# A gated cross-attention and feed-forward block on one core: where the attention's first key weights and context pieces are split

## The chip, the cores and the metric

The kernel runs on one core of a Trainium2 chip. The metric is the device time of one execution in microseconds (us). The engines are TensorE (PE; PEld is its weight load), VectorE (DVE), ScalarE (ACT), GpSimd (POOL) and SyncE (SP), which issues most DMA transfers.

## What is computed

The reference is a two-layer block over x of shape (8, 224, 512), T = 1792 rows: a gated depooling layer, a gated ReLU feed-forward layer, a gated cross-attention and a gated quantised feed-forward layer. What matters here is the cross-attention, cut to its core:

```
q = split_heads(layernorm(x) @ Wq) * 64 ** -0.5          # 16 heads of 64
k, v = split(context @ Wkv)                               # context (8, 750, 1024)
k, v = concat(null_key, k), concat(null_value, v)         # 751 keys
out = softmax(q @ k.T) @ v @ Wout                         # then a layer norm and the gate
```

## The kernel before

All products are float32 made of three products of halves: each operand is rounded to a high half (ACT, a copy into the rounded type) and the rest is its low half (DVE, a subtraction); `three` issues high x high, high x low and low x high (lines 134 to 136). Phases follow one another, with a barrier of all engines between them.

The second phase, `phase_ffn_queries`, runs the first feed-forward over 7 blocks of 256 rows (k = 0 to 6) and then the queries over 7 blocks (k = 7 to 13). A block of queries is 8 tiles (g = 0 to 7) of 128 x 256; they are counted through as e = 0 to 55, so that the last block holds tiles 48 to 55. PE makes tile e in one of four banks of PSUM (it needs the copy of tile e - 4), ACT copies and scales it into one of four stage buffers (line 803; it waits for the store of tile e - 4, `q_kept`), and SP stores it to `qT` in HBM (line 743). After tile 3 of a block PE transposes the rows of the next block; ACT's `hi` copies (line 774) follow tiles 4 and 5, and DVE makes their low halves. SP's order in a block is: a load of x three blocks ahead, in the last block `kv.first` (the attention's first six loads: key weights 1 MB, four context pieces of 376 KB, value weights 1 MB), then the 8 stores. `kv.first` waits for the last transposes, since its buffers lie over the rows.

The third phase, `phase_attention`, has a unit for each of 4 groups of heads and 8 batches. Keys and values of a unit come from 10 projection groups on PE (0 and 1: keys of the first 376 context rows; 2 to 4: values; 5 and 6: keys of the second half; 7 to 9: values), each in one of two banks that ACT and DVE evacuate. Before the loop stands the first unit's part: ACT and DVE split the key weights (step K) and context pieces 0 to 3 (c0 to c3), then the value weights (V) and pieces 4 to 7 (C4 to C7), and then evacuate groups 0 to 9. SP loads two null keys and a null value, then pieces 4 to 7, each after the split of the piece that was in its buffer, the first queries, and the next unit's pieces. DVE turns the null key and value into halves between c3 and V.

Of the kernel before, what the change touches and what calls it, by code (L numbers as in the profile page):

```python
# [637 lines left out]
def phase_ffn_queries(nc, psum, ident, tg, w1, wq, x, y, hh, x1_out, x_in, kv, d):  # L638
# [12 lines left out]
    with Mem(nc, "p2") as m:  # L651
# [48 lines left out]
        with nc.Block() as block:  # L700
            @block.sync
            def _(sp):
                def load_x(k):

                    sp.dma_start(x[:, k % 3], rows("x1", k) if k < CN else rows("x2", k - CN)).then_inc(x_in[k % 3], 16)

                sp.dma_start(b1[:, :], d["b1_cols"]).then_inc(b_in, 16)
                sp.dma_start(b2b[:, :], d["b2"].partition_broadcast(P)).then_inc(b_in, 16)
                for j in range(NI0 // IW):
                    src = d["w2"][P * IW * j:P * IW * (j + 1), :]  # L710
                    sp.dma_start(part(w2raw, j), src.rearrange("(k p) n -> p k n", p=P)).then_inc(w_in[j], 16)
                sp.dma_start(sq[:, :, :].rearrange("p a b -> p (a b)"), slab("w_q", 0)).then_inc(q_in, 16)
                sp.wait_ge(x1_out, 16 * NC * NT)
                load_x(2)
                for t in range(NS + LEAD + 4):
                    if second_slab(t):
                        j = (t - 10) // 4
                        sp.wait_ge(q_out, j + 1)
                        sp.dma_start(slab("wdq", j), st[:, :, :].rearrange("p a b -> p (a b)")).then_inc(q_stored, 16)
                        if j + 1 < NQ:  # L720
                            sp.dma_start(sq[:, :, :].rearrange("p a b -> p (a b)"), slab("w_q", j + 1)).then_inc(q_in, 16)
                    if t % NI0 == LEAD + 2 and t > NI0:
                        c = t // NI0 - 1
                        sp.wait_ge(x_new, CT * c + CT)
                        sp.dma_start(rows("x2", c), x[:, c % 3]).then_inc(x2_out, 16)
                        sp.wait_ge(x2_out, 16 * c + 16)
                        load_x(c + 3)
                    if t == NS - NI0 + NI0 // 2:
                        for j in range(2):
                            sp.wait_ge(h_ready, t)  # L730
                            sp.dma_start(wq_part(wqraw, j), wq_part(d["wq"].rearrange("(k p) n -> p k n", p=P), j)
                                         ).then_inc(wq_in[j], 16)
                for k in range(CN, 2 * CN):
                    if k + 3 < 2 * CN:
                        sp.wait_ge(y_ready, CT * k + CT)
                        load_x(k + 3)
                    if k == 2 * CN - 1:
                        sp.wait_ge(tr_ready, 2 * CT * CN)
                        kv.first(sp)
                    for g in range(NG):  # L740
                        e = (k - CN) * NG + g
                        sp.wait_ge(q_done, e + 1)
                        sp.dma_start(d["qT"][P * g:P * (g + 1), CW * (k - CN):CW * (k - CN + 1)], stage[:, e % RG, :]
                                     ).then_inc(q_kept[e % RG], 16)
                for i in range(RG):
                    sp.wait_ge(q_kept[i], 16 * CN * NG // RG)
                sp.wait_ge(q_stored, 16 * NQ)
# [17 lines left out]
            def _(act):  # L765
# [31 lines left out]
                for k in range(CN, 2 * CN):  # L797
                    for g in range(NG):
                        e = (k - CN) * NG + g
                        act.wait_ge(q_ready, e + 1)  # L800
                        if e >= RG:
                            act.wait_ge(q_kept[e % RG], 16 * (e // RG))
                        a(stage[:, e % RG, :], psum[:, BANKS[e % RG], 0:CW], ACT.Copy, scale=DH ** -0.5).then_inc(q_done, 1)
                        if g in (4, 5) and k + 1 < 2 * CN:
                            hi(k + 1, g - 4)

            @block.vector
            def _(dve):
# [103 lines left out]
                for k in range(CN, 2 * CN):  # L912
                    if k == CN:
                        for n in range(CT):
                            close(CN - 1, n)
                    if k + 1 < 2 * CN:
                        for n in range(CT):
                            row_stats(k + 1, n)
                        aggregate(k + 1)
                        for n in range(CT):  # L920
                            normalise(k + 1, n)
                        for n in range(CT):
                            lo(k + 1, n)

            @block.tensor
            def _(pe):
# [62 lines left out]
class KvLanding:  # L989
# [3 lines left out]
    GW = 4 * DH  # L993
    HW = 376
    LO = M - HW

    def __init__(self, m, d):
        self.d = d
        self.weights = m.sb("wland", [P, 2, KC, self.GW])
        self.context = m.sb("land", [P, 4, 2, self.HW])  # L1000
        self.w_in, self.c_in = [m.sem("wk_in"), m.sem("wv_in")], [m.sem(f"c_in{i}") for i in range(4)]

    def load_weights(self, sp, g, i):

# [30 lines left out]
def phase_attention(nc, psum, ident, kv, d):  # L1035
# [9 lines left out]
    NU = NG * B  # L1045
    with Mem(nc, "p4") as m:
        wland, land, w_in, c_in = kv.weights, kv.context, kv.w_in, kv.c_in
        wh, wl = m.sb("wh", [P, 2, KC, GW], F32R), m.sb("wl", [P, 2, KC, GW], F32R)
        ch, cl = m.sb("ch", [P, 2, KC, HW], F32R), m.sb("cl", [P, 2, KC, HW], F32R)
        kt_ = m.sb("kt", [P, 2, HG, MP], F32R)  # L1050
        v_ = m.sb("v", [P, 2, 6, HG, 2 * DH], F32R)
        q32 = m.sb("q32", [P, HG, S])
        qh, ql = m.sb("qh", [P, 2, HG, S], F32R), m.sb("ql", [P, 2, HG, S], F32R)
        p = m.sb("p", [TT, 4, MP])
        pt = m.sb("pt", [P, 4, 2, 2, S], F32R)
        tmp = m.sb("tmp", [DH, 2 * S])
        both = m.sb("both", [DH, 2 * S])
        ao = m.sb("ao", [P, 2, 2, S])
        negm, rsum, rinv = m.sb("negm", [TT, 4]), m.sb("rsum", [TT, 4]), m.sb("rinv", [TT, 4])
        hold = m.sb("hold", [TT, 4])  # L1060
        nk, nkh = m.sb("nk", [P, 2]), m.sb("nkh", [P, 2], F32R)
        nv, nvr = m.sb("nv", [1, DH]), m.sb("nvr", [1, HG, 2 * DH], F32R)

        s = m.sem
        w_hi, w_lo = s("w_hi"), s("w_lo")
        c_hi, c_lo = s("c_hi"), s("c_lo")
        q_in, q_hi, q_lo = s("q_in"), s("q_hi"), s("q_lo")
        null_in, null_own, null_row = s("null_in"), s("null_own"), s("null_row")
        sc_ready, mx_done, exp_done = s("sc_ready"), s("mx_done"), s("exp_done")
# [48 lines left out]
        with nc.Block() as block:  # L1118
# [72 lines left out]
            def _(act):  # L1191
                def split(step, u, par, wgroup):
# [6 lines left out]
                    elif step == "Q":  # L1199
                        act.wait_ge(q_in, u * 32 + 64)  # L1200
                        nc.scalar.activation(qh[:, 1 - par], q32[:, :, :], ACT.Copy).then_inc(q_hi, 1)
                    else:
                        w, j = u + (1 if step[0] == "C" else 2), int(step[1])
                        act.wait_ge(c_in[j % 4], w * 32 + (j // 4) * 16 + 16)
                        rows_free(act, u, j)
                        nc.scalar.activation(ch[:, j // 4, 2 * (j % 4):2 * (j % 4) + 2, :], land[:, j % 4], ACT.Copy  # L1206
                                             ).then_inc(c_hi, 1)

                def project(u, par, i):

# [35 lines left out]
                            nc.scalar.activation(tmp[:, :], psum[DH:P, 5, 0:2 * S], ACT.Copy).then_inc(at_hi, 1)  # L1246

                act.sem_inc(exp_done, 2)
                for step in ("K", "c0", "c1", "c2", "c3"):
                    split(step, -2, 1, 0)  # L1250
                for step in ("V", "C4", "C5", "C6", "C7"):
                    split(step, -1, 1, 0)
                for i in range(NP):
# [7 lines left out]
            def _(dve):  # L1261
                v = nc.vector

                def split(step, u, par, wgroup):
# [8 lines left out]
                    else:  # L1273
                        w, j = u + (1 if step[0] == "C" else 2), int(step[1])
                        dve.wait_ge(c_hi, w * 8 + j + 1)
                        at = (slice(None), j // 4, slice(2 * (j % 4), 2 * (j % 4) + 2))
                        v.tensor_tensor(cl[at], land[:, j % 4], f(ch[at]), ALU.subtract).then_inc(c_lo, 1)  # L1277

                def project(u, par, i):
                    kind, half, j = group(i)  # L1280
# [46 lines left out]
                            v.tensor_tensor(ao[DH * (h % 2):DH * (h % 2 + 1), par, h // 2, :], both[:, 0:S],  # L1327
                                            both[:, S:2 * S], ALU.add).then_inc(ao_ready, 1)

                dve.sem_inc(c_lo, 4)  # L1330
                dve.sem_inc(at_done, 2)
                dve.sem_inc(ao_ready, 1)
                dve.sem_inc(pj_lo, 2)
                for i in range(4):
                    dve.sem_inc(ao_out[i], 16)
                for step in ("K", "c0", "c1", "c2", "c3"):
                    split(step, -2, 1, 0)

                null = Chain(dve, null_own)
                null.n = 1  # L1340
# [24 lines left out]
            def _(pe):  # L1365
                def project(u, i, wgroup):
# [7 lines left out]
                    for kt in range(KC):  # L1374
                        first, last = kt == 0, kt == KC - 1
                        if kind == "k":
                            c0, c1 = (0, HW) if half == 0 else (HW - LO, HW)
                            cols = slice(P * j, P * (j + 1))
                            ins = three(nc, psum[:, 6 + i % 2, 0:c1 - c0], wh[:, 0, kt, cols], wl[:, 0, kt, cols],
                                        ch[:, half, kt, c0:c1], cl[:, half, kt, c0:c1], first, last)  # L1380
                        else:
                            c0 = ROWS * j - half * LO
                            ins = three(nc, psum[0:ROWS, 6 + i % 2, 0:GW],
                                        ch[:, half, kt, c0:c0 + ROWS], cl[:, half, kt, c0:c0 + ROWS],
                                        wh[:, 1, kt, :], wl[:, 1, kt, :], first, last)
                    ins.then_inc(pj_ready, 1)

# [744 lines left out]
```

## Time and profile before

| | us |
|---|---|
| median of 3 runs (lowest to highest) | 2736.86 (2734.95 to 2737.97) |
| the profiled execution, its own time | 2734.4 |
| its span in the trace | 2732.6 |
| PE busy | 2534.3 (93%) |
| DVE busy | 1785.2 (65%) |
| ACT busy | 1353.7 (50%) |

The span runs from the first to the last instruction in the trace; the execution's own time also holds what lies around it. All times in the rows are us from the span's start. A row of a timeline gives start, duration, engine, line of the kernel, operation, what is written and read, the count of instructions merged, and in brackets how long the engine had been idle before and what ended that. SPq and ACTq are the DMA issues of SP and ACT.

### The profile page before, as it was taken

How to read it: one execution, taken by the hardware profiler on the slowest of the kernel's cores; microseconds unless marked ns; L12 is line 12 of the kernel's file. 1: busy time of each engine (PE TensorE's matmuls, PEld its weight loads, DVE VectorE, ACT ScalarE, POOL GpSimd, SP SyncE). 2: the span in 40 equal slices, each digit the busy share in tenths (PEclk: the TensorE clock that was granted, in tenths of full speed). 3: DMA queues.
4: the chain of work that ended last, by engine and by line, in shares of the span. 5: the costliest groups of instructions: out<-in, count | busy, mean ns of one | idle time of the engine just before them, and what ended most of it. 6: DMA issues, size and time to landing. Idle time of an engine off the chain costs nothing. (4 is left out here: it accounts for less than half of the span.)

```text
span 2732.6 us, 46143 instructions
## 1 busy us (share of the span) xinstructions
PE 2534.3 (93%) x16218; PEld 2365.5 (87%) x16218; DVE 1785.2 (65%) x2929; ACT 1353.7 (50%) x2357; POOL 430.8 (16%) x730
## 2 busy tenths in 40 slices
PE   5899999979999999999999999999999597999179
PEld 4688889979999999999999999999999475989167
DVE  9777875247667776676766776767667474258832
ACT  5421112335555555555655555655555345368732
POOL 3110100001111111111111111111111173011000
PEclk8899999989999999999999999999999798999689
DMA  6512233452222232222233222222221161012411
GB/s 196 184 65 93 76 99 115 132 155 73 80 75 73 82 110 75 75 74 81 84 95 85 75 74 75 81 82 78 74 75 52 46 184 50 27 67 86 169 39 54
DMA packets 177680, 243.57 MB, mean 89 GB/s; under 512 B 11659, under 2 KB 143755, under 8 KB 177540
## 3 DMA queue, kind: packets, MB, share of 16 engines
q1 hardware_dynamic: 176260, 234.41, 28.5%
q10 hardware_dynamic: 1280, 7.35, 0.7%
q8 instruction: 81, 1.33, 0.2%
q14 instruction: 59, 0.48, 0.1%
HBM read 195.57 MB, written 46.14 MB: 88 GB/s over the span
## 5 line engine op out<-in xcount | busy, mean ns | idle before, releaser
L134 PE MATMUL psum<-p_wh,p_ch 128*125 128x256 f32 x1536 | 442.0, 288 | 0.9 <-DVE p_kt L1286 0.9
L136 PE MATMUL psum<-p_wh,p_cl 128*125 128x256 f32 x1536 | 431.2, 281 | 0.0
L135 PE MATMUL psum<-p_wl,p_ch 128*125 128x256 f32 x1536 | 431.1, 281 | 0.0
L1234 ACT ACTIVATE p_p<-psum,p_negm 112x751 f32<-112x751 f32 x256 | 224.9, 884 | 313.8 <-DVE p_negm L1305 313.8
L134 PE MATMUL psum<-p_ch,p_wh 128*128 128x374 f32 (+1 forms) x1024 | 344.6, 337 | 16.0 <-DVE p_cl L1277 16.0
L136 PE MATMUL psum<-p_ch,p_wl 128*128 128x374 f32 (+1 forms) x1024 | 343.2, 335 | 0.0
L135 PE MATMUL psum<-p_cl,p_wh 128*128 128x374 f32 (+1 forms) x1024 | 343.0, 335 | 0.0
L134 PEld LDWEIGHTS psum<-p_wh,p_ch 128*125 128x125 f32 x1536 | 285.4, 186 | 1.1 <-DVE p_kt L1286 1.1
L135 PEld LDWEIGHTS psum<-p_wl,p_ch 128*125 128x125 f32 x1536 | 285.8, 186 | 0.0
L136 PEld LDWEIGHTS psum<-p_wh,p_cl 128*125 128x125 f32 x1536 | 285.2, 186 | 0.0
L1286 DVE TENSOR_TENSOR p_kt<-psum,p_kt 64x376 fp32r<-64x376 f32 (+1 forms) x256 | 140.2, 548 | 210.7 <-ACT p_kt L1217 208.9
L1177 POOL TENSOR_TENSOR p_hold<-p_rinv 112x1 f32<-112x1 f32 x256 | 50.0, 195 | 1333.3 <-DVE p_rinv L1312 1333.3
L1277 DVE TENSOR_TENSOR p_cl<-kv_land,p_ch 128x752 fp32r<-128x752 f32 x256 | 236.8, 938 | 6.3
L1317 DVE TENSOR_TENSOR p_pt<-psum,p_pt 125x448 fp32r<-125x448 f32 (+1 forms) x384 | 226.9, 618 | 13.3 <-ACT p_pt L1242 9.7
L1178 POOL TENSOR_SCALAR p_p<-p_p,p_rinv 112x751 f32<-112x751 f32 x256 | 233.8, 913 | 0.0
L1305 DVE TENSOR_REDUCE p_negm<-psum 112x1 f32<-112x751 f32 x256 | 227.5, 928 | 9.4 <-issue 7.8
L1217 ACT ACTIVATE p_kt<-psum 64x376 fp32r<-64x376 f32 (+1 forms) x256 | 122.5, 479 | 180.4 <-PE psum L136 178.8
L1206 ACT ACTIVATE p_ch<-kv_land 128x752 fp32r<-128x752 f32 x256 | 208.4, 831 | 3.4 <-DMA kv_land<-in_ctx_t 3.4
L1417 PE MATMUL psum<-all_ident,p_p 112*125 112x112 f32 (+1 forms) x1536 | 203.2, 268 | 5.3 <-POOL p_p L1178 4.7
L134 PEld LDWEIGHTS psum<-p_ch,p_wh 128*128 128x128 f32 x1024 | 193.0, 188 | 16.2 <-issue 16.2
L1242 ACT ACTIVATE p_pt<-psum 125x448 fp32r<-125x448 f32 (+1 forms) x384 | 196.0, 547 | 10.1 <-PE psum L1417 5.0
L1417 PEld LDWEIGHTS psum<-all_ident,p_p 112*125 112x125 f32 (+1 forms) x1536 | 191.8, 175 | 9.6 <-POOL p_p L1178 4.9
(264 smaller groups left out, 5836.4 us busy)
## 6 DMA issues: line engine op xcount, KB each, us to landing
kv_land<-in_ctx_t SPq DMA_DIRECT2D x256, 376.0 KB, 3.3
p_q<-scratch_qT SPq DMA_DIRECT2D x64, 224.0 KB, 3.7
p_sq<-in_w_q SPq DMA_DIRECT2D x24, 384.0 KB, 3.6
scratch_wdq<-p_st SPq DMA_DIRECT2D x24, 384.0 KB, 2.6
kv_wland<-in_wkv SPq DMA_DIRECT2D x8, 1024.0 KB, 9.0
p_ctxn<-in_ctx SPq DMA_DIRECT2D x8, 896.0 KB, 9.2
kv_x<-scratch_x SPq DMA_DIRECT2D x14, 512.0 KB, 3.7
scratch_qT<-p_stage SPq DMA_DIRECT2D x56, 128.0 KB, 1.7
```

The costliest lines, as they stand in the source:

```text
L134: nc.tensor.matmul(out, a_hi, b_hi, start=first, stop=False)
L135: nc.tensor.matmul(out, a_hi, b_lo, start=False, stop=False)
L136: return nc.tensor.matmul(out, a_lo, b_hi, start=False, stop=last)
L1178: nc.gpsimd.tensor_scalar(p[:, n % 4, 0:MK], p[:, n % 4, 0:MK], rinv[:, n % 4:n % 4 + 1], 1.0, ALU.mult, ALU.mult).then_inc(norm_done, 1)
L1206: nc.scalar.activation(ch[:, j // 4, 2 * (j % 4):2 * (j % 4) + 2, :], land[:, j % 4], ACT.Copy).then_inc(c_hi, 1)
L1234: nc.scalar.activation(p[:, n % 4, 0:MK], psum[0:TT, 2 * i:2 * i + 2, :].rearrange("p a n -> p (a n)")[:, 0:MK], ACT.Exp, bias=negm[:, n % ...
L1242: nc.scalar.activation(half_of_p(rows, h, c, 0), turned(rows, c), ACT.Copy).then_inc(at_hi, 1)
L1277: v.tensor_tensor(cl[at], land[:, j % 4], f(ch[at]), ALU.subtract).then_inc(c_lo, 1)
L1286: ins = v.tensor_tensor(kt_[DH:P, 1 - par, 2 * j + e, t0:t1], bank[DH * e:DH * (e + 1), 0:t1 - t0], f(kt_[0:DH, 1 - par, 2 * j + e, t0:t1] ...
L1305: v.tensor_reduce(negm[:, n % 4:n % 4 + 1], psum[0:TT, 2 * i:2 * i + 2, :].rearrange("p a n -> p (a n)")[:, 0:MK], AX.X, ALU.max, negate=T ...
L1317: v.tensor_tensor(half_of_p(rows, h, c, 1), turned(rows, c), f(half_of_p(rows, h, c, 0)), ALU.subtract).then_inc(at_done, 1)
L1417: ins = nc.tensor.transpose(psum[0:rows, 4 + c % 2, at:at + TT], p[:, (2 * h + i) % 4, r0:r0 + rows], ident[0:TT, 0:TT])
```

## The change

The stores of the queries move from SP to ACT, each right behind the copy that it stores, with a wait for that copy. In the last block ACT also rounds the key weights (after tile 50) and context pieces 0 to 3 (after tiles 51 to 54), with waits for their loads, and DVE makes their low halves at the end of its part of the phase. Their tiles and semaphores are set up in `KvLanding`, at addresses above 64 KB that the query weights take, over memory of the second phase that is free by then; the attention lays its other tiles around them, and the two context halves become two tiles. The same splits leave the start of the attention.

```diff
@@ phase_ffn_queries, sync
-                    for g in range(NG):
-                        e = (k - CN) * NG + g
-                        sp.wait_ge(q_done, e + 1)
-                        sp.dma_start(d["qT"][P * g:P * (g + 1), CW * (k - CN):CW * (k - CN + 1)], stage[:, e % RG, :]
-                                     ).then_inc(q_kept[e % RG], 16)
@@ phase_ffn_queries, scalar
                         a(stage[:, e % RG, :], psum[:, BANKS[e % RG], 0:CW], ACT.Copy, scale=DH ** -0.5).then_inc(q_done, 1)
+                        act.wait_ge(q_done, e + 1)
+                        act.dma_start(d["qT"][P * g:P * (g + 1), CW * (k - CN):CW * (k - CN + 1)], stage[:, e % RG, :]
+                                      ).then_inc(q_kept[e % RG], 16)
                         if g in (4, 5) and k + 1 < 2 * CN:
                             hi(k + 1, g - 4)
+                        if g == 2 and k + 1 == 2 * CN:
+                            act.wait_ge(kv.w_in[0], 16)
+                            a(kv.wh[:, 0], kv.weights[:, 0], ACT.Copy).then_inc(kv.w_hi, 1)
+                        if 3 <= g <= 6 and k + 1 == 2 * CN:
+                            act.wait_ge(kv.c_in[g - 3], 16)
+                            a(kv.piece(kv.ch, g - 3), kv.context[:, g - 3], ACT.Copy).then_inc(kv.c_hi, 1)
@@ phase_ffn_queries, vector (at its end)
+                dve.sem_inc(kv.c_lo, 4)
+                dve.wait_ge(kv.w_hi, 1)
+                v.tensor_tensor(kv.wl[:, 0], kv.weights[:, 0], f(kv.wh[:, 0]), ALU.subtract).then_inc(kv.w_lo, 1)
+                for j in range(4):
+                    dve.wait_ge(kv.c_hi, j + 1)
+                    v.tensor_tensor(kv.piece(kv.cl, j), kv.context[:, j], f(kv.piece(kv.ch, j)), ALU.subtract
+                                    ).then_inc(kv.c_lo, 1)
@@ KvLanding
+        _, self.wh, self.wl, self.ch, self.cl = m.passing(
+            ("under", [P, self.UNDER], F32), ("wh", [P, 2, KC, self.GW], F32R), ("wl", [P, 2, KC, self.GW], F32R),
+            ("ch", [P, KC, self.HW], F32R), ("cl", [P, KC, self.HW], F32R))
...
+    def piece(self, tile, j):
+        return tile[:, 2 * j:2 * j + 2, :]
@@ phase_attention
-        ch, cl = m.sb("ch", [P, 2, KC, HW], F32R), m.sb("cl", [P, 2, KC, HW], F32R)
+        ch, cl = [kv.ch, m.sb("ch1", [P, KC, HW], F32R)], [kv.cl, m.sb("cl1", [P, KC, HW], F32R)]
...
@@ phase_attention, scalar and vector, before the loop
-                for step in ("K", "c0", "c1", "c2", "c3"):
-                    split(step, -2, 1, 0)
```

## Rows read from the trace of the kernel before

**Rows 1.** The page's first line.
```profile
span 2732.6 us, 46143 instructions
```
**Rows 2.** The timeline of PE from 529 to 605 us.
```profile
530.99 1.04 PE L933 MATMUL psum<-all_ident,kv_y 128*128 128x128 f32 x8
...
549.01 0.28 PE L136 MATMUL psum<-p_yh,w_ql 128*128 128x256 f32 x1
565.29 0.65 PE L134 MATMUL psum<-p_ch,p_wh 128*128 128x376 f32 x1 [16.00 <-DVE p_cl L1277]
...
575.47 0.28 PE L134 MATMUL psum<-p_wh,p_ch 128*125 128x256 f32 x1
```
**Rows 3.** Stretches: length, busy PE, PEld, DVE, ACT, POOL; clock, DMA share, GB/s.
```profile
549.30:552.60 3.30, 0.00 (x0) 0.00 (x0) 0.00 (x0) 0.00 (x0) 0.00 (x0) 0.95 0.85 281
...
565.30:575.50 10.20, 10.20 (x49) 10.20 (x50) 7.66 (x13) 4.29 (x6) 0.00 (x0) 0.80 1.00 304
```
**Rows 4.** The timeline of ACT from 533 to 572 us.
```profile
533.77 0.59 ACT L774 ACTIVATE p_yh<-psum 128x512 fp32r<-128x512 f32 x1
...
542.13 0.38 ACT L803 ACTIVATE p_stage<-psum 128x256 f32<-128x256 f32 x1 [1.06 <-PE psum L136]
...
552.64 1.34 ACT L803 ACTIVATE p_stage<-psum 128x256 f32<-128x256 f32 x4 [8.69 <-DMA scratch_qT<-p_stage]
557.55 1.91 ACT L1198 ACTIVATE p_wh<-kv_wland 128x2048 fp32r<-128x2048 f32 x1 [3.57 <-PEq L90]
559.37 2.97 ACT L1206 ACTIVATE p_ch<-kv_land 128x752 fp32r<-128x752 f32 x4
...
565.79 0.83 ACT L1206 ACTIVATE p_ch<-kv_land 128x752 fp32r<-128x752 f32 x1 [1.65 <-DMA kv_land<-in_ctx_t]
...
570.07 0.83 ACT L1206 ACTIVATE p_ch<-kv_land 128x752 fp32r<-128x752 f32 x1 [0.53 <-DMA kv_land<-in_ctx_t]
571.53 0.97 ACT L1217 ACTIVATE p_kt<-psum 64x376 fp32r<-64x376 f32 x2 [0.63 <-PE psum L136]
```
**Rows 5.** The timeline of SP's DMA issues from 538 to 566 us.
```profile
538.60 0.43 SPq L1006 DMA_DIRECT2D kv_wland<-in_wkv  x1
...
542.16 3.58 SPq L743 DMA_DIRECT2D scratch_qT<-p_stage  x1
...
558.84 0.43 SPq L1151 DMA_DIRECT2D p_nv<-in_null_kv  x1
562.66 2.92 SPq L1012 DMA_DIRECT2D kv_land<-in_ctx_t  x4
```
**Rows 6.** The timeline of DVE from 559 to 573 us.
```profile
559.49 2.29 DVE L1269 TENSOR_TENSOR p_wl<-kv_wland,p_wh 128x2048 fp32r<-128x2048 f32 x1 [22.96 <-ACT p_wh L1198]
561.70 3.49 DVE L1277 TENSOR_TENSOR p_cl<-kv_land,p_ch 128x752 fp32r<-128x752 f32 x4
...
566.25 2.27 DVE L1269 TENSOR_TENSOR p_wl<-kv_wland,p_wh 128x2048 fp32r<-128x2048 f32 x1
...
572.53 1.11 DVE L1286 TENSOR_TENSOR p_kt<-psum,p_kt 64x376 fp32r<-64x376 f32 x2 [0.60 <-ACT p_kt L1217]
```
**Rows 7.** The query stores' line: issue min/median/max in ns, starts; landing.
```profile
L743 SPq DMA_DIRECT2D scratch_qT<-p_stage x56: 332/333/3581, 468.0 to 554.4; - x56
...
DMA to landing us min/median/max: 1.7/1.7/10.4
```
**Rows 8.** The first key weights (the load issued at 538.6): landing.
```profile
DMA to landing us min/median/max: 5.6/5.6/5.6
```
**Rows 9.** DMA issues on ACT, by line: count, ns min/median/max, starts.
```profile
L1831 ACTq DMA_DIRECT2D scratch_upT<-all_y_all x8: 343/343/412, 2433.3 to 2501.5; - x8
L368 ACTq DMA_DIRECT2D p_uh<-p_bh x2: 594/612/630, 25.2 to 25.9; - x2
```
**Rows 10.** DMA issues by line: KB each, median us to landing.
```profile
p_v<-p_nvr SPq DMA_DIRECT2D x2, 2.0 KB, 4.7
```
**Rows 11.** All waits of PE from 605 to 2132 us: total, times, longest.
```profile
PE psum L1402 <- issue: 3.0, 2, 1.6
```

More of the change, by code:

```diff
@@ L995 @@
     LO = M - HW
+    UNDER = 2 * KD * FF0
+    HOME = 4 * KC * GW + 2 * KC * HW
     def __init__(self, m, d):
@@ L1001, in __init__ @@
         self.w_in, self.c_in = [m.sem("wk_in"), m.sem("wv_in")], [m.sem(f"c_in{i}") for i in range(4)]
+        _, self.wh, self.wl, self.ch, self.cl = m.passing(
+            ("under", [P, self.UNDER], F32), ("wh", [P, 2, KC, self.GW], F32R), ("wl", [P, 2, KC, self.GW], F32R),
+            ("ch", [P, KC, self.HW], F32R), ("cl", [P, KC, self.HW], F32R))
+        self.w_hi, self.w_lo, self.c_hi, self.c_lo = m.sem("w_hi"), m.sem("w_lo"), m.sem("c_hi"), m.sem("c_lo")
+    def piece(self, tile, j):
+        return tile[:, 2 * j:2 * j + 2, :]
     def load_weights(self, sp, g, i):
@@ L1047, in phase_attention @@
         wland, land, w_in, c_in = kv.weights, kv.context, kv.w_in, kv.c_in
-        wh, wl = m.sb("wh", [P, 2, KC, GW], F32R), m.sb("wl", [P, 2, KC, GW], F32R)
-        ch, cl = m.sb("ch", [P, 2, KC, HW], F32R), m.sb("cl", [P, 2, KC, HW], F32R)
         kt_ = m.sb("kt", [P, 2, HG, MP], F32R)
         v_ = m.sb("v", [P, 2, 6, HG, 2 * DH], F32R)
+        pt = m.sb("pt", [P, 4, 2, 2, S], F32R)
+        nvr, nv = m.sb("nvr", [1, HG, 2 * DH], F32R), m.sb("nv", [1, DH])
+        m.sb("rest", [P, kv.UNDER - (2 * HG * MP + 2 * 6 * HG * 2 * DH + 2 * 4 * 2 * S + 2 * HG * DH + DH)])
+        m.sb("home", [P, kv.HOME])
+        wh, wl = kv.wh, kv.wl
+        ch, cl = [kv.ch, m.sb("ch1", [P, KC, HW], F32R)], [kv.cl, m.sb("cl1", [P, KC, HW], F32R)]
         q32 = m.sb("q32", [P, HG, S])
@@ L1054, in phase_attention @@
         p = m.sb("p", [TT, 4, MP])
-        pt = m.sb("pt", [P, 4, 2, 2, S], F32R)
         tmp = m.sb("tmp", [DH, 2 * S])
@@ L1061, in phase_attention @@
         nk, nkh = m.sb("nk", [P, 2]), m.sb("nkh", [P, 2], F32R)
-        nv, nvr = m.sb("nv", [1, DH]), m.sb("nvr", [1, HG, 2 * DH], F32R)
         s = m.sem
-        w_hi, w_lo = s("w_hi"), s("w_lo")
-        c_hi, c_lo = s("c_hi"), s("c_lo")
+        w_hi, w_lo = kv.w_hi, kv.w_lo
+        c_hi, c_lo = kv.c_hi, kv.c_lo
         q_in, q_hi, q_lo = s("q_in"), s("q_hi"), s("q_lo")
@@ L1205, in split @@
                         rows_free(act, u, j)
-                        nc.scalar.activation(ch[:, j // 4, 2 * (j % 4):2 * (j % 4) + 2, :], land[:, j % 4], ACT.Copy
-                                             ).then_inc(c_hi, 1)
+                        nc.scalar.activation(kv.piece(ch[j // 4], j % 4), land[:, j % 4], ACT.Copy).then_inc(c_hi, 1)
                 def project(u, par, i):
@@ L1275, in split @@
                         dve.wait_ge(c_hi, w * 8 + j + 1)
-                        at = (slice(None), j // 4, slice(2 * (j % 4), 2 * (j % 4) + 2))
-                        v.tensor_tensor(cl[at], land[:, j % 4], f(ch[at]), ALU.subtract).then_inc(c_lo, 1)
+                        v.tensor_tensor(kv.piece(cl[j // 4], j % 4), land[:, j % 4], f(kv.piece(ch[j // 4], j % 4)),
+                                        ALU.subtract).then_inc(c_lo, 1)
                 def project(u, par, i):
@@ L1328, in unit @@
                                             both[:, S:2 * S], ALU.add).then_inc(ao_ready, 1)
-                dve.sem_inc(c_lo, 4)
                 dve.sem_inc(at_done, 2)
@@ L1335, in _ @@
                     dve.sem_inc(ao_out[i], 16)
-                for step in ("K", "c0", "c1", "c2", "c3"):
-                    split(step, -2, 1, 0)
                 null = Chain(dve, null_own)
@@ L1379, in project @@
                             ins = three(nc, psum[:, 6 + i % 2, 0:c1 - c0], wh[:, 0, kt, cols], wl[:, 0, kt, cols],
-                                        ch[:, half, kt, c0:c1], cl[:, half, kt, c0:c1], first, last)
+                                        ch[half][:, kt, c0:c1], cl[half][:, kt, c0:c1], first, last)
                         else:
@@ L1383, in project @@
                             ins = three(nc, psum[0:ROWS, 6 + i % 2, 0:GW],
-                                        ch[:, half, kt, c0:c0 + ROWS], cl[:, half, kt, c0:c0 + ROWS],
+                                        ch[half][:, kt, c0:c0 + ROWS], cl[half][:, kt, c0:c0 + ROWS],
                                         wh[:, 1, kt, :], wl[:, 1, kt, :], first, last)
```

## The prediction

> **What bounds the kernel now.** The page comes first: one core, a span of 2732.6 us [rows 1], TensorE (PE) busy for 93% of it, so only a place where PE stands still can give time back. The timeline of PE around the seam between the query stage and the attention shows one: its last query product starts at 549.01, and the first key product starts at 565.29 after 16.00 us of idle, ended by the VectorE line that makes the low half of a context piece [rows 2]. From there PE runs without a gap to 575.47, where the third projection group (the first values, from here "group 2") starts. The table of stretches says what the gap does to the clock: granted 0.95 in the first 3.3 us of it, a mean of 0.80 in the first 10 us after it [rows 3].
>
> ScalarE's (ACT) timeline splits the gap in three [rows 4]. First, from 549 to 552.64 ACT stands before the evacuation of query tile 52, idle for 8.69 us since tile 51, and what ends it is a landing of a query store. SyncE's (SP) queue says why [rows 5]: the first attention loads, six of them and 3.5 MB, were issued from 538.60 on, and the store of tile 48, whose stage buffer tile 52 needs, stood behind them in the same queue. Its issue alone took 3.58 us (332 ns is the least of 56) and it landed 10.4 us after issue (the median is 1.7) [rows 7]. Second, from 552.64 the last four tiles are copied (1.34 us), the last store is issued at 554.4 and lands 1.7 later, 556.1, and the phases change: ACT's first attention work starts at 557.55, 1.45 after that landing. Third, from 557.55 ACT rounds the key weights (1.91) and four context pieces (2.97 together) while VectorE (DVE) follows with 2.29 and 3.49 [rows 4, 6], which ends PE's wait. The data of this third part had landed by 552.64 at the latest.
>
> **The change, part by part.** *Stores go to ACT.* 56 DMA issues leave SP and stand on ACT, each behind a wait for the copy that ACT has just made. The same 128 KB store costs SP 332 ns to issue; ACT's own issues in this trace take 343 ns for a large transfer and 594 to 630 for tiny ones [rows 7, 9]. I take 0.34, being the one with the same many rows, and keep 0.6 as the dear end. With 0.05 for the wait (my estimate; the copies' own spacing leaves no more) a tile costs ACT 0.38 + 0.05 + 0.34 = 0.77, against a period of 0.38 + 1.06 = 1.44 at which PE delivers [rows 4]. The two copies of the next block's rows, 0.59 each [rows 4], stand behind tiles 4 and 5 of a block: 0.77 + 0.59 = 1.36 is still under 1.44, and the second is done 1.44 + 0.77 + 0.59 = 2.80 after tile 4 was ready, while PE starts the next block at 4.32. So 1.5 is left for DVE's one instruction. PE's cover is four banks, 4.32 us of lag. Cost on PE: nothing.
>
> *SP runs ahead.* Without the stores, SP's only wait before the first attention loads is for the last transposes, which end at 530.99 + 1.04 = 532.03 [rows 2]; it issued them at 538.60 before, so 6.57 earlier. The key weights landed 5.6 after issue [rows 8], so 537.7; all six loads had landed by 552.64 (14.0 after the first issue), so by 546.1. The loads of x also go out earlier, into buffers that are free: nothing.
>
> *Splits inside the last block.* ACT's queue behind tile 50, ready at 542.13 (tiles come 1.44 apart, so tile 55 at 549.33): store issued by 542.90; key weights, next start 1.82 later (557.55 to 559.37 [rows 4]), 544.72; tile 51 to 545.49; context piece 0, next start 0.71 later by (2.97 - 0.83) / 3, 546.21; then 0.77 + 0.72 per tile and piece three times more, 550.68; tile 55 is copied and its store issued at 551.11. The weights are wanted at 542.90 and there at 537.7; piece 3 is wanted at 549.96 and there by 546.1. Behind these waits on ACT stand only the evacuations; PE ends at 549.33, as now, since tile 55 needs only tile 51's bank. DVE has nothing else in this block and ends with the last piece at about 551.7. The store of tile 55 lands at 552.8 (1.7), and 1.45 later, at 554.26, ACT starts the attention: 3.29 earlier than 557.55.
>
> *The attention starts without them.* PE's first key product needs only what is done, so it starts at about 554.4 and not 565.29. Its first two groups took 575.47 - 565.29 = 10.18 [rows 2], the slow clock included, and I keep that, as PE has idled 5 us, longer than the 3.3 in which the clock began to fall [rows 3]. Group 2 could start at 564.6. But what is late next is the second half of the context, whose loads SP issues in the attention, behind three small ones that end at 558.84 + 0.43, 1.72 after ACT's start [rows 5]. So piece 4 is issued at 556.03 and lands 3.13 later (562.66 to 565.79), 559.16. Pieces 4 to 7 then follow within 4.28 (565.79 to 570.07 [rows 4]): 563.44. ACT has them ahead of the evacuation of group 0 in its order: 0.83 for piece 7, 0.97 for group 0, then DVE 1.11 [rows 4, 6] makes 566.4, and group 2 waits for that bank. A new stall of 1.8 us; before, this chain was hidden behind the first two groups.
>
> The sum: group 2 starts at 566.4 and not 575.47, 9.1 us less. From 605 to 2132 PE is idle for 3.0 us in all [rows 11], so the attention hands this on to the end. Span 2732.6 - 9.1 = 2723.5; the profiled execution's own 2734.4 becomes 2725.3; the median of the runs, 2736.86, is 2.5 above that execution, and I forecast **2727.8**.
>
> Bounds of the unknown terms: if the second half lands without delay, the stall is 0 and the gain 10.9. If the small null key and value loads, which DVE waits for ahead of the value weights, land as slowly as the copies of the null row did (4.7 [rows 10]), then from 554.26 + 1.29 + 4.7 = 560.25 come 1.1 of casts (from 565.19 to 566.25 [rows 6]), 2.29, 3.49 and 1.11: group 2 at 568.2, a gain of 7.2. ACT's issue at 0.6 adds 0.26 on each of the five stores from tile 50 to 54, 1.3; both together leave 5.9. The forecast's own range is a gain of 5.9 to 10.9, 2726.0 to 2731.0.
>
> **Rivals.** *The stores still queue behind the loads.* If the DMA engines serve both queues in the order of issue, the store of tile 44 lands when tile 48's did, 552.64 - 6.57 = 546.07, and tile 48 is copied then and not at 539.25. The chain of ACT above runs from there: 0.77 three times, 1.82, then 0.77 and 0.72 four times, so tile 55's store goes out at 556.6, 5.5 later. A gain of 3.6 is left: 2733.3, within the 0.2% (5.5 us) that a measurement of this kernel can tell. For it: the 10.4 of tile 48. Against: that was one queue, and no row shows both queues loaded.
> The Trainium skill, "DMA: Bandwidth & Descriptors", section "Issuing engines are not separate DMA queues", speaks for this rival: all transfers run on the same 16 DMA engines and interleave, and a second issuer saves only issue time. By it alone the sum would be this 3.6. The same page, section "Queues, rings and completion order", has each engine take turns between SP's ring and ACT's; by that a short store gets past a long load, as I forecast. No row of before decides.
>
> *ACT itself is held.* If the issue blocks as that one did, not for 3.58 but until the loads are through (546.07), the row copies for the last block come late: 0.59, 0.77, 0.59 and DVE's half put the block's start near 548.7 and not 537.81, 10.9 late: slower by 1.8, 2738.7, not to be told from no change. Against: the ring that was full is SP's.
>
> *The loop pays.* The tiles of the attention change their addresses in SBUF, and the context's halves become two tiles. PE has no idle in the loop to hide it: 0.5 us on each of 32 units (some 48 us each) costs 16 and turns the gain into a loss of 6.9, 2743.8; from 0.28 per unit on the gain is gone. Against: shapes, strides and order of every read stay. This is the one that ends slower.
>
> **How the numbers follow.** Forecast 0.78, stores behind loads 0.11, ACT held 0.04, the loop pays 0.05; 0.02 for a gain past 10.9. Faster by over 0.2% (under 2731.4): 0.80; within: 0.15 (the first two rivals); slower: 0.05. The range reaches from a little past the best case to the first rival: 2725.0 to 2733.5.
>
> **What would show it.** Right: the first attention load near 532; stores on ACT landing in some 2 us while loads run; ACT's last store near 551; PE's gap about 5 us and not 16; the first key product released by no split; a new short wait before group 2, ended by DVE's evacuation of group 0. Wrong: landings of several us for tiles 44 to 51, PE idle inside the query stage, or longer units in the loop.

## The result, and the profile after

The changed kernel takes 2733.23 us in the median of 20 runs (2727.57 to 2738.52), the kernel before 2738.31 in as many (2734.95 to 2741.18): a ratio of 0.9981, with a 95% interval of 0.9974 to 0.9987. That is 5.1 us less by the medians, where 9.1 were forecast. The profiled execution has a span 5.0 shorter than [rows 1].

```profile
span 2727.6 us, 46143 instructions
```

PE's timeline around the end of the query stage, to be read against [rows 2]:

```profile
550.04 0.28 PE L136 MATMUL psum<-p_yh,w_ql 128*128 128x256 f32 x1
555.76 0.68 PE L134 MATMUL psum<-kv_ch,kv_wh 128*128 128x376 f32 x1 [5.44 <-DVEq L1352]
...
567.56 0.38 PE L134 MATMUL psum<-kv_wh,kv_ch 128*125 128x256 f32 x1 [1.13 <-DVE p_kt L1306]
```

PE's wait is 5.44 and not 16.00, and no split ends it, but DVE's sequencer at the opening of the phase. A new wait of 1.13 stands before the first values, ended by the low half of a key tile. From here on "the seam" is the time from the start of PE's last query product to the start of its first value product: 575.47 - 549.01 = 26.46 before, 567.56 - 550.04 = 17.52 after. It is 8.9 shorter. The whole execution gained 5.0: the seam began 1.03 later than before, and 2.9 were lost behind it. What that is, the experiments had to say.

The stretches of the seam (columns as in [rows 3]):

```profile
550.30:553.60 3.30, 0.02 (x1) 0.00 (x0) 1.88 (x2) 1.78 (x4) 0.00 (x0) 1.00 0.29 102
553.60:555.70 2.10, 0.00 (x0) 0.00 (x0) 0.00 (x0) 0.14 (x1) 0.10 (x1) 0.53 0.08 28
555.70:567.50 11.80, 10.67 (x48) 10.36 (x48) 8.04 (x14) 6.92 (x9) 0.00 (x0) 0.79 0.82 238
```

PE idles, and the granted clock falls from 1.00 to 0.53 (of 2.4 GHz, so nearly the lower level of 1.2) before it works again; the first two groups then keep PE busy for 10.67 where they took 10.18 before.

ACT's timeline, against [rows 4]:

```profile
540.99 0.38 ACT L798 ACTIVATE p_stage<-psum 128x256 f32<-128x256 f32 x1 [1.76 <-DMA scratch_qT<-p_stage]
...
542.06 0.38 ACT L798 ACTIVATE p_stage<-psum 128x256 f32<-128x256 f32 x1 [0.69 <-DMA scratch_qT<-p_stage]
...
543.44 0.38 ACT L798 ACTIVATE p_stage<-psum 128x256 f32<-128x256 f32 x1 [0.99 <-DMA scratch_qT<-p_stage]
543.86 0.34 ACTq L800 DMA_DIRECT2D scratch_qT<-p_stage  x1
544.24 1.91 ACT L806 ACTIVATE kv_wh<-kv_wland 128x2048 fp32r<-128x2048 f32 x1 [0.41 <-ACT p_stage L798]
...
552.52 0.34 ACTq L800 DMA_DIRECT2D scratch_qT<-p_stage  x1
555.57 1.91 ACT L1221 ACTIVATE kv_wh<-kv_wland 128x2048 fp32r<-128x2048 f32 x1 [3.07 <-PEq L90]
...
564.56 0.83 ACT L1229 ACTIVATE p_ch<-kv_land 128x752 fp32r<-128x752 f32 x1 [0.89 <-DMA kv_land<-in_ctx_t]
565.29 0.95 ACT L1239 ACTIVATE p_kt<-psum 64x376 fp32r<-64x376 f32 x2
```

Tiles 48, 49 and 50 still wait for a store. Their brackets hold 1.76, 0.69 and 0.99, but ACT's ordinary wait for PE is in them: tile 47 was copied at 538.84 as PE delivered it, tiles come 1.44 apart, so tile 48 was ready at 540.28 and its copy was 0.7 late. Before, tile 52 was 7.6 late (552.64 - 542.13 - 2 x 1.44 [rows 4]). The last store leaves at 552.52; piece 7 of the context is split at 564.56, and only behind it group 0 is evacuated, at 565.29, though PE had finished it some 3 us before: that is the new wait before the values.

SP's issues, against [rows 5]; then the stores' own line on ACT, against [rows 7], for all 56; then the landing of the last twelve alone:

```profile
533.09 0.37 SPq L1027 DMA_DIRECT2D kv_wland<-in_wkv  x1
...
556.86 0.43 SPq L1174 DMA_DIRECT2D p_nv<-in_null_kv  x1
557.34 1.92 SPq L1033 DMA_DIRECT2D kv_land<-in_ctx_t  x4
```
```profile
L800 ACTq DMA_DIRECT2D scratch_qT<-p_stage x56: 338/338/406, 466.4 to 552.5; - x56
...
DMA to landing us min/median/max: 1.7/1.7/6.3
```
```profile
DMA to landing us min/median/max: 1.7/5.0/6.0
```

The first attention load is issued 16.95 ahead of the last query product; before, it was 10.41. The last of the six loads is issued at 536.13 and lands 12.5 later, at 548.6. The seven stores issued from 534.93 to 543.86 land in 5.0 to 6.0 (the median of 5.0 takes in five later ones): more than the 1.7 of a free queue, less than the 10.4 of tile 48's store behind the loads in SP's own queue. The store of 537.82 lands after 5.5, at 543.3, so it got past a load that was issued before it. The store of tile 44, issued at 534.93, lands at 540.9, and for this tile 48 waits, ready at 540.28.

### The profile page after: what moved, and what is told of

It reads as the page before. It is cut to its first block and busy times, and to the rows that moved or that the text cites. A ratio compares the mean times of both kernels' runs of the same rounds, so it can differ in the third digit from the quotient of the medians.

```text
span 2727.6 us, 46143 instructions
## 1 busy us (share of the span) xinstructions
PE 2537.7 (93%) x16218; PEld 2367.8 (87%) x16218; DVE 1784.2 (65%) x2929; ACT 1354.1 (50%) x2357; POOL 429.0 (16%) x730
## 5 line engine op out<-in xcount | busy, mean ns | idle before, releaser
L134 PE MATMUL psum<-kv_wh,p_ch 128*125 128x256 f32 x768 | 223.8, 291 | 0.9 <-DVE p_kt L1306 0.9
L134 PE MATMUL psum<-kv_wh,kv_ch 128*125 128x256 f32 x768 | 218.4, 284 | 1.1 <-DVE p_kt L1306 1.1
L135 PE MATMUL psum<-kv_wl,p_ch 128*125 128x256 f32 x768 | 216.1, 281 | 0.0
L136 PE MATMUL psum<-kv_wh,p_cl 128*125 128x256 f32 x768 | 216.1, 281 | 0.0
L136 PE MATMUL psum<-kv_wh,kv_cl 128*125 128x256 f32 x768 | 215.2, 280 | 0.0
L135 PE MATMUL psum<-kv_wl,kv_ch 128*125 128x256 f32 x768 | 215.1, 280 | 0.0
L1445 PE MATMUL psum<-p_pt,p_v 125*128 125x448 f32 (+1 forms) x768 | 184.6, 376 | 11.0 <-DVE p_pt L1337 11.0
L1419 PE MATMUL psum<-p_kt,p_qh 128*112 128x512 f32 (+1 forms) x512 | 172.1, 349 | 3.4 <-issue 3.4
L134 PE MATMUL psum<-p_ch,kv_wh 128*128 128x374 f32 x512 | 173.0, 338 | 0.0
L136 PE MATMUL psum<-kv_ch,kv_wl 128*128 128x376 f32 x512 | 172.5, 337 | 0.0
```

The source lines that it names most:

```text
L134: nc.tensor.matmul(out, a_hi, b_hi, start=first, stop=False)
L135: nc.tensor.matmul(out, a_hi, b_lo, start=False, stop=False)
L136: return nc.tensor.matmul(out, a_lo, b_hi, start=False, stop=last)
L1419: nc.tensor.matmul(out, qh[:, par, h, cols], kt_[:, par, h, BK * b:c1], start=True, stop=False)
L1445: ins = nc.tensor.matmul(psum[:, 5, 0:2 * S], v_[0:rows, par, t, h, :], pt[0:rows, slot, t % 2].rearrange("p a t -> p (a t)"), start=t == ...
```

## The experiments

Two theories were to be told apart. **A**: the seam pays in every execution what it paid here, and the rest of the execution is spread by several us whatever the seam does. **B**: the seam itself varies, as stores get past the loads in some executions only. Two more came up on the way: **D**, that the attention's loop pays for the tiles' new addresses, and **E**, a steady loss outside the seam. Totals are ratios to the kernel before, run beside it, with the 95% interval; the seam and the span without it are of each run's profiled execution:

```
run              seam    span - seam   ratio of the times (95% interval)
before           26.46   2706.1
b_again          26.63   2709.6        (profile only)
e5_layout_only   27.77   2707.3        0.9996 (0.9987 to 1.0005)
changed          17.52   2710.1        0.9981 (0.9974 to 0.9987)
e0_again         18.60   2703.3        0.9968 (0.9955 to 0.9980)
e0_third         17.45   2710.0        0.9980 (0.9971 to 0.9989)
e1_stores_only   21.42   2713.6        0.9984 (0.9975 to 0.9993)
e2_splits_only   23.13   2708.9        0.9987 (0.9978 to 0.9996)
e3_ahead         18.91   2710.1        0.9970 (0.9961 to 0.9979)
e4_ahead_tail    17.79   2706.2        0.9971 (0.9960 to 0.9981)
e7_ahead_early   18.39   2712.0        0.9965 (0.9951 to 0.9978)
e8_two_ahead     16.98   2707.8        0.9971 (0.9960 to 0.9982)
e9_two_early     15.72   2713.4        0.9957 (0.9943 to 0.9970)
```

**The same kernels again (no edit).** e0_again and e0_third are the changed kernel, b_again is the kernel before.

> The changed kernel once more. Seam here means the time from the start of PE's last query product to the start of its first value product in the attention: 26.5 us before, 17.5 in the profiled execution of the changed kernel, 8.9 less, while the runs as a whole gained 5.1. Theory A: the seam pays this 8.9 in every execution and the missing 4 us are lost in other phases, where PE's half-clock stretches fall differently; then the seam is again 17.5 within 0.5, and the time at half clock outside the seam differs by several us from the other execution. Theory B: the seam itself varies, as stores get past the loads in some executions only; then this seam is 20 to 23.

> The kernel before once more, for the spread of its parts from one execution to another. Theory A: the seam is 26.5 within 0.5 again, while the span less the seam (2706.1 in the first execution; 2703 to 2714 in five executions of the changed kernel and its variants) moves by several us. Theory B (the seam itself moves): the seam is off by over 2.

> The changed kernel a third time, for the size of the total. The seam should be 17.5 to 18.6 again (26.5 before). Theory A (what the seam gains reaches the end and the rest is spread from one execution to another): the median of this call is 6 to 10 us under the kernel before. Theory E (a steady loss of some 3 us sits outside the seam): 3 to 6 us under it.

The seam of the changed kernel was 17.52, 18.60 and 17.45, that of the kernel before 26.46 and 26.63: 8.7 less by the means. The 18.60 is 1.1 over the first execution, where A allowed 0.5, but short of the 20 to 23 of B: B falls. What moves between the three is the new wait, 1.1, 2.2 and 1.7; in e0_again the landing of piece 7 took 7.1. This is how PE's waits from 540 to 572 read there (total, times, longest):

```profile
PE psum L134 <- DVEq L1352: 5.2, 1, 5.2
PE psum L134 <- DVE p_kt L1306: 2.2, 1, 2.2
```

The span without the seam goes from 2703.3 to 2713.6 over the thirteen executions and doesn't follow the seam; for the changed kernel alone it is 2703.3 to 2710.1. One stretch shows how the same program can differ. From the loop's first exponential to the end of the attention the kernel before took 1572.65 in the first execution and 1577.40 in b_again; the table of stretches for the one and then the other, the whole of it and its last part:

```profile
2132.00:2176.60 44.60, 23.76 (x104) 19.49 (x102) 20.40 (x38) 16.07 (x33) 8.47 (x16) 0.74 0.02 8
603.95:2176.60 1572.65, 1548.73 (x10757) 1496.52 (x10755) 1085.39 (x1866) 883.35 (x1739) 271.54 (x512) 0.99 0.27 76
```
```profile
602.60:2180.00 1577.40, 1553.71 (x10757) 1501.03 (x10755) 1085.37 (x1866) 883.74 (x1739) 271.56 (x513) 0.99 0.27 76
2132.00:2180.00 48.00, 28.29 (x109) 23.39 (x107) 20.92 (x39) 16.54 (x34) 8.52 (x17) 0.67 0.02 7
```

The same 10757 products keep PE busy 4.98 longer; in the last unit of the loop, where PE has pauses, the granted clock is 0.67 and not 0.74 (the second window is 3.4 longer), while DVE, ACT and POOL are busy for the same time within 0.4 over the whole stretch. So the time at the lower clock level was not the same in these two executions, here; that other stretches vary likewise is not shown. The runs' mean clocks fit it: of the 20 runs of the changed kernel, the seven with a mean granted clock of 0.963 to 0.965 took 2735.6 in the mean, the thirteen with 0.966 or 0.967 took 2731.5.

The totals of the changed kernel, 20, 6 and 11 runs, lie 5.2, 9.2 and 5.8 under the kernel before by their means, 6.0 over all 37 (20 x 5.2 + 6 x 9.2 + 11 x 5.8, divided by 37). Against the seam's 8.7 that is 2.7 short. The third call was to part A from E by its median, and that lies 4.97 under the kernel before: within E's 3 to 6, outside A's 6 to 10. The spans without the seam can't decide it: their means are 2707.8 in three executions of the changed kernel and 2707.9 in two of the kernel before, but the three alone spread over 6.8. Against E as a cost of the change speaks that the seven variants below that move the stores, the splits or both gained, by their means, what their seams gained within 1.1. So E is neither shown nor excluded.

**e1_stores_only.** The stores go to ACT, the splits stay in the attention:

```diff
-                        if g == 2 and k + 1 == 2 * CN:   # and the four pieces, and DVE's halves
...
+                for step in ("K", "c0", "c1", "c2", "c3"):
+                    split(step, -2, 1, 0)
```

> Only the stores move to ACT; key weights and pieces 0 to 3 are split at the start of the attention again. Theory A: the last store goes out 0.4 after PE's last tile, lands 1.7 later, the phases change in 1.45, the splits take 7.7 and the first two groups 10.2, with no stall before the values: a seam of 21.8, 4.6 less than before, and a total between 0 and 5 us less. Theory B (stores behind loads): tile 48 waits some 7 us for its buffer, seam 24 to 26, no gain.

```profile
548.79 0.28 PE L136 MATMUL psum<-p_yh,w_ql 128*128 128x256 f32 x1
...
560.31 0.65 PE L134 MATMUL psum<-kv_ch,kv_wh 128*128 128x376 f32 x1 [11.23 <-DVE kv_cl L1286]
...
570.21 0.28 PE L134 MATMUL psum<-kv_wh,kv_ch 128*125 128x256 f32 x1
```

In PE's timeline the low half of a context piece ends the wait again, and there is none before the values. The seam is 21.42 where 21.8 was expected: moving the stores alone is worth 5.1, and the total gained as much (4.8 by the means). This move does two things that no run here parts: the stores no longer stand behind the loads, and SP, rid of the stores, issues the first load 16.95 ahead of the last query product and not 10.41. Issuing the loads that early with the stores still on SP was not tried.

**e2_splits_only.** The splits move, the stores stay on SP:

```diff
-                        act.dma_start(d["qT"][...], stage[:, e % RG, :]).then_inc(q_kept[e % RG], 16)
...
+                        sp.dma_start(d["qT"][...], stage[:, e % RG, :]).then_inc(q_kept[e % RG], 16)
```

> Only the splits move; the stores stay on SP behind the first attention loads. Tile 52 waits for the store of tile 48 (3.6 us after PE's last product), then ACT copies four tiles and three pieces, 3.6 more, last landing and phase change 3.2, then 10.2 and a stall of 1.9 before the values: a seam of 22.7, 3.8 less than before; both parts of the change are then worth about 4 each. If the splits alone make the gain, the seam is 17.5 to 19.

ACT's timeline and PE's:

```profile
550.45 0.38 ACT L803 ACTIVATE p_stage<-psum 128x256 f32<-128x256 f32 x1 [5.44 <-DMA scratch_qT<-p_stage]
```
```profile
546.71 0.28 PE L136 MATMUL psum<-p_yh,w_ql 128*128 128x256 f32 x1
...
557.04 0.68 PE L134 MATMUL psum<-kv_ch,kv_wh 128*128 128x376 f32 x1 [10.05 <-DVEq L1354]
569.84 0.39 PE L134 MATMUL psum<-kv_wh,kv_ch 128*125 128x256 f32 x1 [2.10 <-DVE p_kt L1308]
```

Tile 52 waits for the store behind the loads, 3.74 past the start of PE's last product. The seam is 23.13 (22.7 expected): 3.4 of gain, 3.2 in the total. Both parts are needed, and 5.1 + 3.4 is the 8.5 to 8.7 of both.

**e5_layout_only.** The stores are back on SP and the splits back in the attention, so that of the change only the new addresses and the split context tile are left:

```diff
-        ch, cl = m.sb("ch", [P, 2, KC, HW], F32R), m.sb("cl", [P, 2, KC, HW], F32R)
+        ch, cl = [kv.ch, m.sb("ch1", [P, KC, HW], F32R)], [kv.cl, m.sb("cl1", [P, KC, HW], F32R)]
```

> The new addresses of the attention's tiles and the two context tiles alone: stores on SP, splits at the start of the attention. Theory A: no change, ratio 1 within 0.1%, seam 26.5, first exponential of the loop to the end of the attention 1573 to 1577 as in the others. Theory D (the loop pays for the new addresses): some 2 to 4 us slower, and that stretch longer by as much in every execution; this would be the 3 to 4 us that the seam gained and the total did not.

No change in the total, and the stretch from the first exponential to the end of the attention is 1573.5. D, some 2 to 4 us slower, falls: the interval ends at a ratio of 1.0005, 1.4 us. The seam of this execution is 27.77, 1.2 over the mean of the kernel before; its first two groups took 10.99 where they took 10.18.

**e3_ahead.** The loads of pieces 4 to 7 go into the query stage too and leave the attention's start:

```diff
                         kv.first(sp)
+                        for j in range(4, 8):
+                            sp.wait_ge(kv.c_lo, j + 1)
+                            kv.load_context(sp, 0, j)
```

> The changed kernel with one more move: SP issues the loads of pieces 4 to 7 in the query stage, each after the low half of the piece that was in its buffer; ACT's order is kept. The phase changes as in the changed kernel, as the last of these loads is issued before the last store lands. If the wait before the first values is that of the second half's landing, it is gone: seam 16 to 16.5, where two executions of the changed kernel had 17.5 and 18.6. If it is that of the null loads, the seam is 17 or more.

The waits of PE, and the last store among the DMA issues from 551 to 552 (KB, us to landing):

```profile
PE psum L134 <- DVEq L1353: 7.8, 1, 7.8
PE psum L134 <- DVE p_kt L1307: 0.4, 1, 0.4
```
```profile
scratch_qT<-p_stage ACTq DMA_DIRECT2D x1, 128.0 KB, 4.2
```

The wait before the values is gone but for 0.4, so it was that of the second half's landing. But the seam is 18.91: the last store now runs beside these loads (issued from 547.92 on, the store at 551.30), lands 4.2 after its issue and not 1.7, and the phase changes that much later. The expectation of 16 to 16.5 missed this.

**e4_ahead_tail and e7_ahead_early.** The same loads ahead, and ACT's order in the last block changed: in e4 pieces 2 and 3 behind the last store, in e7 all splits two tiles earlier.

```diff
-                        if 3 <= g <= 6 and k + 1 == 2 * CN:
+                        for j in {3: (0,), 4: (1,), NG - 1: (2, 3)}.get(g, ()) if k + 1 == 2 * CN else ():   # e4
+                        if 1 <= g <= 4 and k + 1 == 2 * CN:                                                 # e7
```

> The changed kernel with two more moves: SP issues the loads of pieces 4 to 7 inside the query stage, each after the low half of the piece that was there, and ACT splits pieces 2 and 3 only behind the last store. If the short wait before the first values came from the late second half, it is gone (1.1), and the last store goes out 1.4 earlier: a seam of 15, 2.5 less than the changed kernel's 17.5. If the wait came from the null loads instead, the seam is 16. Total: 2 to 3 below the changed kernel, so 7 to 8 below the kernel before.

> As the kernel with the second half loaded ahead, and ACT's splits stand two tiles earlier in the last block (key weights behind tile 48, pieces 0 to 3 behind 49 to 52). ACT then uses the slack of tiles 49 and 50, the last store goes out 0.6 earlier and DVE ends 2 earlier: seam 15.4 to 16. If the early splits make ACT so late that PE waits for a bank, PE idles inside the last block and the seam's start moves by as much.

The seams are 17.79 and 18.39. The last store leaves 1.4 after the last query product in e4 and 2.0 in e7 (2.5 in the changed kernel), but the loads ahead hold up the change of phase as in e3. Both expectations missed for that reason.

**e8_two_ahead and e9_two_early.** Only pieces 4 and 5 ahead (the edit is against e3); e9 with the splits two tiles earlier as well.

```diff
-                        for j in range(4, 8):
+                        for j in range(4, 6):
...
+                for j in range(6, 8):
+                    piece(0, 0, j)
                 queries(0, 0, 0)
```

> The changed kernel with only pieces 4 and 5 loaded ahead in the query stage, pieces 6 and 7 in the attention. With all four ahead the wait before the first values was gone, but the last store landed 4.2 us after its issue and not 1.7, as it shared the DMA engines with them, and the phase changed that much later. Two pieces should be through before the last store: phase change as in the changed kernel (first key product 5.5 to 5.8 after the last query product), no wait before the values, seam 15.8 to 16.6. If two pieces are enough to hold the last store, the first key product comes at 7 or later.

> As the kernel with two pieces ahead, and ACT's splits two tiles earlier, which in the run with four ahead brought the last store from 2.4 to 2.0 us behind the last query product. Seam 15.3 to 16.2, total 1 to 3 us under the changed kernel.

In e8 the last two stores still land a little late (3.4 and 2.2), a wait of 0.5 is left before the values, and the seam is 16.98, 0.4 over what was expected. In e9 everything is earlier by some tenths; PE's timeline, and the landing of its last two stores:

```profile
549.99 0.28 PE L136 MATMUL psum<-p_yh,w_ql 128*128 128x256 f32 x1
554.91 0.44 PE L134 MATMUL psum<-kv_ch,kv_wh 128*128 128x376 f32 x1 [4.64 <-DVEq L1355]
...
565.71 0.38 PE L134 MATMUL psum<-kv_wh,kv_ch 128*125 128x256 f32 x1 [0.73 <-DVE p_kt L1309]
```
```profile
DMA to landing us min/median/max: 1.7/1.7/1.7
```

The seam is 15.72, 10.7 under the kernel before, and the ratio 0.9957 (0.9943 to 0.9970) beside 0.9980 (0.9971 to 0.9989) of the changed kernel beside it on the same chip: the lowest ratio of all, from five runs, 11.0 under the kernel before by the means. That is 5.2 under the changed kernel, where 1 to 3 were expected and the seam accounts for 1.7; the rest is not explained.

## Why the prediction was right or wrong

*Stores on ACT.* Right: 338 ns an issue (0.34 taken), PE idle nowhere in the last block.

*What the loads do to the stores.* Missed. The forecast had them land in some 2 us, the first rival in 10.4; those beside the loads took 5.0 to 6.0, several us as the text's own sign of being wrong has it. Tile 48 waited for its buffer, the value weights landed 12.5 after issue and not 10.6, and the last store left 2.48 after the start of the last query product, where 551.11 - 549.01 = 2.10 had been worked out: 0.4 of the seam, of which 0.3 is tile 50's delay. The first rival's mechanism fell nevertheless: by it tile 48 would have been copied 6.8 late (546.07 - 539.25), and it was 0.7. The Trainium skill, "DMA: Bandwidth & Descriptors", section "Queues, rings and completion order", has each DMA engine take turns between the rings of SP and ACT; the landings of 5.0 to 6.0, between 1.7 and 10.4, agree. Another section of that page of the Trainium skill, "Issuing engines are not separate DMA queues", has a second issuer save only issue time; the measurement differs and decides: the store of 537.82 landed 5.3 ahead of the value weights, whose load had been issued before it. How much of e1's 5.1 this is worth, beside the earlier start of the loads, stays open.

*SP ahead, splits inside the block.* Right: the first load 16.95 ahead of the last product (16.98 worked out), all splits done before the phase changed, the first key product 5.72 after the last query product (5.4).

*The second half of the context late next.* Right in kind and place: 1.1, 2.2 and 1.7 (1.8 worked out), and e3, which takes the lateness away, has 0.4 left. The first two groups, put at the 10.18 of before, took 10.67, at a mean granted clock of 0.79.

*The seam's sum.* 9.1 worked out, 8.9 in the first execution, 8.7 by the means. In the first execution the last store's 0.4 and the first two groups' 0.5, both missing from the sum, are nearly made up for by the new wait, 1.1 and not 1.8.

*Handing it on to the end.* This is the step that failed: the text had the attention hand 9.1 on to the end, and the median fell by 5.1 (3.6 to 7.1 by the interval). What lies outside the seam was taken for fixed, from one execution in which PE had 3.0 of idle from 605 to 2132 [rows 11]; the runs of one kernel spread over 11 us (2727.57 to 2738.52), and in the one stretch looked at it was PE's busy time that moved, at the lower clock, and not its idle time. Spread alone doesn't explain it, as the interval of the 20 runs ends short of the seam's 8.7. All eight variants gained in the mean what their seams gained, within 2.5; the changed kernel over its 37 runs is 2.7 short of it, and this remainder stays open.

*The number.* The seam was foreseen; that the median lies inside the stated range is luck. The forecast's own range, 2726.0 to 2731.0, doesn't hold 2733.23. The wider one does because it was drawn out to the first rival, at 2733.3, whose time the median meets to 0.1 though its mechanism didn't happen. The gain of 5.1 is 0.19%, so it ended in the outcome "within 0.2%", which had been given 0.15. Of the 5.4 between 2727.8 and 2733.23, 1.45 is the starting point: three runs of the kernel before had a median of 2736.86, twenty have 2738.31.

*ACT held, the loop pays.* ACT's 56 issues took 406 ns at most, so none was held; that SP's ring was full is read from one issue of 3.58 and no run tests it. The layout alone left the total as it was.

## What to carry to other kernels

A transfer that the next step waits for should not share a queue with the bulk loads ahead of it; on the other issuing engine it landed in about half the time (5.0 to 6.0 for 10.4), and the loads could start earlier as well. Loads hidden ahead of a phase change have a price where the last store of the phase is what the change waits for: four of them cost 2.5 there (4.2 for 1.7) and gained 1.3 (a wait of 1.7 in the mean, 0.4 left). A gain read off one stretch of a profile should be set against the spread of the rest, here some 10 us between executions: it took repeated runs to see that the seam's gain was steady, and even 37 did not bring the whole of it into the total.

## What was not expected of the hardware

The span outside the seam differed by 6.8 between three executions of the same program (2703.3 to 2710.1), and by 10.3 over all thirteen executions of these kernels (to 2713.6). In the stretch looked at, PE's busy time alone made it, 1548.73 and 1553.71 for the same 10757 products, and the granted clock of the part where PE pauses was 0.74 in one and 0.67 in the other.
